# One stage for both attentions and the row phases between and behind them

## The edit

The first row phase stays a stage of its own (`first_phase`). All that lay between it and the mixture of experts becomes one block, `core_phase`, without barriers inside. Each attention is cut by query blocks 0 to 3, 4 and 5, 6 and 7, which with 8 key-value heads and two layers gives 48 sets and 640 score steps. The row work is cut into six sections (c0 for query blocks 0 to 3, 4 and 5, 6 and 7, then the same for c1). The slots of five sections are spread over stretches of score positions, and each engine does the hops of a slot after its work for the same score position (`LATER` is 0 for all). The last section runs behind the last score.

All row products share two PSUM banks, A and B, in a fixed order; before the row work begins, these two banks serve as a fourth unit bank and a third score bank. The probabilities have four buffers, where there were six. The softmax division is done for each set, by a chain of DMAs, a reciprocal on VectorE and a product on GpSimd. The queries and keys of a set are loaded three sets ahead. In the mixture of experts the shared tiles are now loaded from DRAM, transposed and split like the gathered ones.

```diff
+def first_phase(nc, name, const, v_of, io):
+    x, ident, neg_half = (const[k] for k in ("x", "ident", "neg_half"))
+    plan = Plan(range(0, 4 * NB, 4), ["first_stats"] + A_HOPS, range(NB))
...
+QUERIES = [(0, 4), (4, 6), (6, 8)]
+KINDS = len(QUERIES)
+PACKS = [[[(0, 0, 512, 0)], [(3, 384, 128, 0), (1, 128, 384, 128)], [(2, 256, 256, 0)]],
+         [[(kb, 0, 256, 0), (kb + 1, 0, 256, 256)] for kb in (0, 2)] + [[(5, 128, 128, 0), (4, 0, 256, 128)]],
+         [[(kb, 0, 256, 0), (kb + 1, 0, 256, 256)] for kb in (0, 2, 4)] + [[(7, 128, 128, 0), (6, 0, 256, 128)]]]
+DIAGONAL = [[0, 1, 2], [2], [3]]
+UNITS = [[(j, qb, k0, min(512, (qb + 1) * P - k0)) for pair in range(first, end, 2) for j in range(REP)
+          for qb in (pair, pair + 1) for k0 in range(0, (qb + 1) * P, 512)] for first, end in QUERIES]
+MAXIMA = [REP * (end - first) for first, end in QUERIES]
+SETS = KINDS * LAYERS * NKV
...
+SLOTS = 4
+P_BUFS, U_BUFS, E_BUFS = 4, 3, 2
+VALUES_AT = ((3, 7, 11), (3, 6, 10), (3, 6, 10, 14))
+OUTPUT_AT = 5
+READY_AT, SPLIT_AT, TURN_AT = (0, 0, 2), (0, 0, 4), (5, 5, 8)
...
+    places = [[] for _ in range(SCORE0[-1] + 1)]
+    first = list(range(UNIT0[2]))
+    places[0] = [("unit", u) for u in first[:24]] + [("turn", 0)] + [("unit", u) for u in first[24:]]
+    since = 0
+    for x in range(1, SETS):
+        ready, turn = (SCORE0[x - 1] + at[kind_of(x - 1)] for at in (READY_AT, TURN_AT))
+        places[turn].insert(0, ("turn", x))
+        if x >= 2:
+            gaps = [p + 1 for p in range(max(since - 1, 0), ready - 1) for _ in range(weight(p))]
+            for u in range(UNIT0[x], UNIT0[x + 1]):
+                places[gaps[(u - UNIT0[x]) * len(gaps) // (UNIT0[x + 1] - UNIT0[x])]].append(("unit", u))
+        since = ready
+    return places
...
+EARLY_U, EARLY_E = UNIT0[10], E_AT["score", SCORE0[9]]
+U_BANK, U_SINCE = ring(UNIT0[-1], EARLY_U, 1, U_BUFS)
+E_BANK, E_SINCE = ring(len(IN_E), EARLY_E, 1, E_BUFS)
...
+D_HOPS = ["d_high", "d_low", "d_project", "d_project1", "d_project2", "d_project3", "d_copy", "d_stats", "d_rstd", "d_w", "d_apply", "d_add",
+          "d_next"]
+F_HOPS = ["f_rstd", "f_w", "f_apply", "f_turn", "f_take", "f_logits", "f_max", "f_exp", "f_choose", "f_weigh",
+          "f_turn_w", "f_mix", "f_sum", "f_next", "g_rstd", "g_w", "g_apply", "g_add", "g_next"]
+M_HOPS = ["m_rstd", "m_w", "m_apply", "m_turn", "m_take", "m_logits", "m_exp", "m_choose", "m_count", "m_slot", "m_scatter"]
+P_HOPS = ["a_rstd", "a_w", "a_apply", "a_turn", "a_high", "a_low", "p_q0a", "p_q0b", "p_q0c", "p_q0d", "p_q0r", "p_q1a", "p_q1b",
+          "p_q1c", "p_q1d", "p_q1r", "p_ka", "p_kb", "p_kc", "p_kd", "p_kr", "p_va", "p_vb", "r_1", "r_2", "r_3"]
+FIRST_HOPS, LATER_HOPS = D_HOPS + F_HOPS + P_HOPS, D_HOPS + M_HOPS
+SECTIONS = [Plan((0, 9, 46, 55), FIRST_HOPS, range(0, 4)), Plan((0, 9), FIRST_HOPS, range(4, 6)),
+            Plan((0, 9), FIRST_HOPS, range(6, 8)), Plan((0, 7, 14, 21), LATER_HOPS, range(0, 4)),
+            Plan((0, 7), LATER_HOPS, range(4, 6)), Plan((0, 7), LATER_HOPS, range(6, 8))]
+SPAN = [(SCORE0[9] + 12, SCORE0[20] + 8), (SCORE0[20] + 10, SCORE0[27]), (SCORE0[27] + 2, SCORE0[35] + 8),
+        (SCORE0[35] + 10, SCORE0[41] + 8), (SCORE0[41] + 12, SCORE0[48] - 2)]
+LATER = {"PE": 0, "POOL": 0, "ACT": 0, "DVE": 0, "SP": 0}
+LAST = len(SECTIONS) - 1
...
+    places = [[] for _ in range(SCORE0[-1])]
+    for n, (start, end) in enumerate(SPAN):
+        free = [p for p in range(start, end) if p - SCORE0[set_of(p)] not in VALUES_AT[kind_of(set_of(p))]]
+        for slot in range(SECTIONS[n].slots):
+            places[free[slot * len(free) // SECTIONS[n].slots]].append((n, slot))
+    return places
...
+REGION = {"d_project": "A", "f_mix": "A", "p_va": "A", "f_turn": "B", "f_logits": "B", "f_turn_w": "B", "a_turn": "B",
+          "p_q0a": "B", "p_q1a": "B", "p_ka": "B", "m_turn": "B", "m_logits": "B", "m_count": "B"}
+IN_TURN = {region: [(n // KINDS, hop, i) for n, plan in enumerate(SECTIONS) for hop, i in plan.order()
+                    if REGION.get(hop) == region and (hop[0] != "p" or i % 2)] for region in "AB"}
...
+def core_phase(nc, const, v_of, io, moe):
...
+        psA, psB = (b.ps(f"psR{n}", [P, 512]) for n in range(2))
+        psU.append(psA)
+        psE.append(psB)
+        regions = {"A": psA[:], "B": psB[:]}
...
+        def given_back(layer, hop, i):
+            quarter = i // 2
+            return {"d_project": (s_copied, NB * layer + i + 1), "f_turn": (s_hT, i + 1), "f_logits": (s_exp, i + 1),
+                    "f_turn_w": (s_wT, i + 1), "f_mix": (s_o0, i + 1), "a_turn": (s_n_lo, i + 1),
+                    "p_q0a": (s_rope, ropes(3 * quarter + 1)), "p_q1a": (s_rope, ropes(3 * quarter + 2)),
+                    "p_ka": (s_rope, ropes(3 * quarter + 3)), "p_va": (s_v, quarter + 1), "m_turn": (s_mTc, i + 1),
+                    "m_logits": (s_ge, i + 1), "m_count": (s_place, i + 1)}[hop]
...
+            def take_den(X):
+                sp.wait_ge(s_ob, X + 1)
+                wide = queries(X) // 32
+                sp.dma_start(den[:, 0:wide], ob[X % 2][HD:P:32, 0:queries(X)]).then_inc(s_den, 16)
+            def put_rden(X):
+                sp.wait_ge(s_rden, X + 1)
+                wide = queries(X) // 32
+                sp.dma_start(io["rden"][X % 2, :, 0:queries(X)].rearrange("h (a t) -> h a t", t=wide), rden[:, 0:wide]
+                             ).then_inc(s_rden_out, 16)
+            def take_inv(X):
+                sp.wait_ge(s_rden_out, 16 * (X + 1))
+                for j in range(REP):
+                    sp.dma_start(inv[32 * j:32 * j + 32, 0:queries(X)],
+                                 io["rden"][X % 2, j:j + 1, 0:queries(X)].to_broadcast([32, queries(X)])).then_inc(s_inv, 16)
...
+            for X in range(SETS):
+                c = kind_of(X)
+                for s in range(SCORE0[X + 1] - SCORE0[X]):
+                    p = SCORE0[X] + s
+                    if s == 0 and X + 3 < SETS:
+                        load(X + 3)
+                    if p - 5 in split_at and split_at[p - 5] + 1 < len(splits):
+                        weights(split_at[p - 5] + 1)
+                    if X >= 2 and s == 2:
+                        take_inv(X - 2)
+                    if X + 1 < SETS and s == TURN_AT[c] + 1:
+                        rows(X + 1)
+                    if X >= 1 and s == OUTPUT_AT + 2:
+                        take_den(X - 1)
+                    if X >= 2 and s == 9:
+                        put_ctx(X - 2)
+                    if X >= 1 and s == 11:
+                        put_rden(X - 1)
+                    for n, (start, _) in enumerate(SPAN):
+                        if p == start - 2:
+                            attended(n // KINDS, SECTIONS[n].blocks[0])
+                            attended(n // KINDS, SECTIONS[n].blocks[1])
+                    for n, slot in SLOTS_AFTER[p - LATER["SP"]]:
...
+            def divide(X):
+                pool.wait_ge(s_inv, 16 * REP * (X + 1))
+                at = slice(0, queries(X))
+                nc.gpsimd.tensor_tensor(ob[X % 2][:, at], ob[X % 2][:, at], inv[:, at], ALU.mult).then_inc(s_on, 1)
...
+            for X in range(SETS):
+                c = kind_of(X)
+                for s in range(SCORE0[X + 1] - SCORE0[X]):
+                    p = SCORE0[X] + s
+                    if X + 1 < SETS and s == SPLIT_AT[c]:
+                        split_maxima(X + 1)
+                    if s == 0 and X >= 1:
+                        causal(X - 1, len(PACKS[kind_of(X - 1)]) - 1)
+                    elif s % REP == 0 and s // REP - 1 in DIAGONAL[c]:
+                        causal(X, s // REP - 1)
+                    if X >= 2 and s == 5:
+                        divide(X - 2)
+                    if p in split_at:
+                        split(split_at[p])
+                    for n, slot in SLOTS_AFTER[p - LATER["POOL"]]:
+                        SECTIONS[n].step(slot, parts[n // KINDS], oldest_first=False)
+            causal(SETS - 1, len(PACKS[KINDS - 1]) - 1)
+            divide(SETS - 2)
+            divide(SETS - 1)
+            for slot in range(SECTIONS[LAST].slots):
+                SECTIONS[LAST].step(slot, parts[1], oldest_first=False)
...
+                    exps(X, s)
+                    if X + 1 < SETS and s == TURN_AT[c] - 1:
+                        take_rows(X + 1)
+                    if X >= 1 and s == OUTPUT_AT:
+                        take_output(X - 1)
+                    if p in split_at:
+                        split(split_at[p])
+                    for n, slot in SLOTS_AFTER[p - LATER["ACT"]]:
+                        SECTIONS[n].step(slot, parts[n // KINDS])
+            take_output(SETS - 1)
+            for slot in range(SECTIONS[LAST].slots):
+                SECTIONS[LAST].step(slot, parts[1])
...
+            def opened(layer, hop, i):
+                turn = IN_TURN[REGION[hop]]
+                n = turn.index((layer, hop, i))
+                if n:
```

(166 more changed lines are left out.)

1483 lines of the change are left out of this document (772 added, 711 removed).

## The program it belongs to

```python
x = L0_attn_hidden_states                                  # [1, 1024, 512], float32
x = x + layernorm(attention0(layernorm(x)))                # qkv + bias, RoPE, softmax, dense + bias
x = x + layernorm(router_mix(layernorm(x)))                # softmax over 64, top 8
x = x + layernorm(attention1(layernorm(x)))                # qkv, interleaved RoPE, softmax, w_o
x = x + layernorm(moe(layernorm(x)))                       # sigmoid gate, top 4 of 16, shared expert
```

```python
scores = einsum('bqhd,bkhd->bhqk', q, k) * scale           # causal mask
probs = softmax(scores)
ctx = einsum('bhqk,bkhd->bqhd', probs, v)
```

## The kernel as it stood

| | |
|---|---|
| time, median of 3 runs | 1299.68 us (1296.47 to 1302.01) |
| the profiled execution, time and span | 1288.83 us, 1286.4 us |
| TensorE products busy | 997.1 us (78%) |
| VectorE busy | 803.0 us (62%) |
| ScalarE busy | 628.9 us (49%) |
| GpSimd busy | 391.5 us (30%) |
| DMA traffic | 128.34 MB, mean 100 GB/s |

### Profiler output for the unedited kernel

How to read it: one execution, slowest core, us unless ns; L and a number is a source line. 1 busy time by engine, 2 the same in 40 slices (tenths; PEclk the granted TensorE clock), 3 DMA queues, 4 the chain that set the end, 5 groups by cost and what they waited for, 6 DMA issues and landing times. The chain is left out here.

```text
span 1286.4 us, 20612 instructions
## 1 busy us (share of the span) xinstructions
PE 997.1 (78%) x6918; PEld 668.3 (52%) x6918; DVE 803.0 (62%) x1740; ACT 628.9 (49%) x1218; POOL 391.5 (30%) x566
## 2 busy tenths in 40 slices
PE   0968999999716998499999996356199999998920
PEld 0863444444214578434444431245199888988920
DVE  2658888887024788398888850367326565665636
ACT  2320677777712444117777775233136665666611
POOL 2341222112203454302112221156311444544423
PEclk9985999999956799759999999677599999999965
DMA  5136122100062102551320001341145777777453
GB/s 190 46 94 108 37 44 56 29 14 10 12 208 64 34 13 62 113 91 22 59 47 10 12 10 27 107 88 32 58 148 185 251 226 230 255 244 251 158 211 133
DMA packets 82183, 128.34 MB, mean 100 GB/s; under 512 B 21483, under 2 KB 54251, under 8 KB 77108
## 3 DMA queue, kind: packets, MB, share of 16 engines
q1 hardware_dynamic: 72756, 105.22, 29.4%
q0 software_dynamic: 9344, 22.07, 5.3%
HBM read 101.52 MB, written 30.57 MB: 103 GB/s over the span
## 5 line engine op out<-in xcount | busy, mean ns | idle before, releaser
L1075 DVE TENSOR_REDUCE b_mraw<-b_psU 128x1 f32<-128x512 f32 (+3 forms) x768 | 368.0, 548 | 83.3 <-PE b_psU L1101 50.3
L1057 ACT ACTIVATE b_pt<-b_psE 128x512 f32<-128x512 f32 (+1 forms) x640 | 307.8, 566 | 127.5 <-PE b_psE L1114 124.6
L1098 PE MATMUL b_psU<-b_k,b_q 96*128 96x512 bf16 (+3 forms) x768 | 250.3, 358 | 45.2 <-DMA b_k<-k_parts_scratch 32.0
L1114 PE MATMUL b_psE<-b_q,b_k 99*128 99x512 bf16 (+3 forms) x768 | 220.2, 329 | 8.8 <-ACT b_pt L1057 3.4
L1004 POOL TENSOR_SCALAR_AFFINE_SELECT b_pt<-b_pt 128x512 f32<-128x512 f32 (+1 forms) x96 | 76.0, 792 | 353.9 <-DVE b_nm L1079 177.4
L1134 PE MATMUL b_psO<-b_pt,v 128*32 128x512 f32 (+3 forms) x1536 | 145.2, 495 | 1.4 <-POOL b_pt L1004 0.9
L1098 PEld LDWEIGHTS b_psU<-b_k,b_q 96*128 96x128 bf16 x768 | 76.6, 101 | 125.8 <-DVE b_mraw L1075 72.0
L1114 PEld LDWEIGHTS b_psE<-b_q,b_k 99*128 99x128 bf16 x768 | 70.2, 98 | 108.2 <-ACT b_pt L1057 61.6
L1549 PE MATMUL m_psG<-m_x_hi,m_gu_hi 128*128 128x256 f32 x416 | 120.6, 290 | 0.0
L1549 PE MATMUL m_psG<-m_x_hi,m_gu_lo 128*128 128x256 f32 x416 | 118.4, 285 | 0.0
L1549 PE MATMUL m_psG<-m_x_lo,m_gu_hi 128*128 128x256 f32 x416 | 118.3, 284 | 0.0
(11 more groups left out here) (261 smaller groups left out, 1873.9 us busy)
## 6 DMA issues: line engine op xcount, KB each, us to landing
m_raw_gu<-in_gu SPq DMA_DIRECT2D x27, 1024.0 KB, 4.9
m_raw_dn<-in_dn SPq DMA_DIRECT2D x27, 512.0 KB, 4.4
b_q<-q_parts_scratch SPq DMA_DIRECT2D x16, 384.0 KB, 7.3
b_q<-q_parts_scratch SPq DMA_DIRECT2D x16, 256.0 KB, 7.9
ctx_scratch<-b_ob SPq DMA_DIRECT2D x128, 32.0 KB
c_inv<-rden_scratch SPq DMA_DIRECT2D x64, 64.0 KB
c_ctx_raw<-ctx_scratch SPq DMA_DIRECT2D x16, 256.0 KB, 3.6
q_parts_scratch<-a_piece SPq DMA_DIRECT2D x24, 128.0 KB
```

What stands on the lines that cost most here:

```text
L1057: nc.scalar.activation(pt[x % P_BUFS][:, j, 0:width], psE[(REP * x + j) % E_BUFS][:, 0:width], ACT.Exp, scale=scale).then_inc(s_p, 1)
L1075: nc.vector.tensor_reduce(at, psU[u % U_BUFS][:, 0:nk], AX.X, ALU.max).then_inc(s_max, 1)
L1098: last = nc.tensor.matmul(out[:, 0:nk], q[0:STACK, g * REP + j, qb * P:(qb + 1) * P], k[0:STACK, g, k0:k0 + nk], start=True, stop=not diag ...
L1114: last = nc.tensor.matmul(psE[x % E_BUFS][:, col:col + w], k[rows, g, kb * P:(kb + 1) * P], q[rows, g * REP + j, q0:q0 + w], start=True, s ...
```

## Measured

The edit cost 7.1% of the run time.

The kernel after took 1393.09 us (median of 4 runs, 1381.70 to 1396.61), the kernel before beside it 1298.08 us. The ratio is 1.0712, with a 95% interval of 1.0645 to 1.0780: the change made the kernel slower. The profiled execution has a span of 1394.9 us.

The account below looks back on a forecast made before the run. TensorE was taken to bound the attention. Lead 20, score steps 448, row products 120, tail 65 and stalls 120 us gave 773 us against 832; 1299.7 - 59 + 10 gave about 1250 us, range 1190 to 1315.

Parts of the forecast that it names:

- the 773 us that were forecast for it: From the first unit matmul to the MoE's first up matmul: 773 us after the change, against 832 us before.
- the busy time of the score steps: In the merged attention: 640 score steps at 0.70 us, 448 us, with row products and stalls added separately.
- a division priced at nothing in them: Softmax division: only the last set's divide chain was named, within the 65 us behind the last score.
- 120 us of row products at the full clock: Row work beside the score steps: some 146 us in the old row phases, about 120 us at the full clock.
- the lump for idle time: In the score steps: 120 us allowed for stalls, giving 1.07 us for a step in the mean.
- the 65 us for the tail: Behind the last score: the last two blocks and the last set's divide chain, 65 us as an estimate.
- Stalls at the handovers: In steps with row work: every hop waits for another engine at the same score position; within the 120 us for stalls.
- The scarce banks: In steps with row work: three unit banks, two score banks and two row-product banks, within the 120 us for stalls.
- The prediction's gain: In the row phases: one stage can fill TensorE's idle time and the drains around it; 773 us against 832.
- the lead: Before the first score: a lead of units, 20 us as an estimate.
- the mixture of experts: In the MoE: four more turns and splits and a later first tile cost about 10 us.
- The other way the time could end: Costlier handovers: a mean step of 1.20 us, stage 853 us, kernel 1331 us; slower had chance 0.15.

## Looking back

### Why the prediction was wrong

The prediction said 1250 us, faster by 50 us; measured were 1393.09 us, slower by 7.1%.

**The main cause.** The merged stage took 928 us for the 832 us of the separate phases, and two properties of it are worth those 97 us. The first is the softmax division done anew for each of 48 sets, by loads, a reciprocal, a store, four loads and a product on GpSimd: with that chain left out and the outputs undivided the stage took 861 us, 67 us less. The second is that each engine does its row step at the same score position: with TensorE's row hops one position later and nothing else changed the stage took 897 us, 31 us less. With both together it took 830 us, so their gains add. This does not mean that the division was free before: the kernel before divides too, once per phase, at a price that no run measured. It says that without the chain and the lockstep the merged stage would only have come level, 57 us short of the 773 us that were forecast for it.

**The step that failed: the busy time of the score steps, and a division priced at nothing in them.** The prediction took the score steps of the old attention at 0.70 us each, 448 us, added 120 us of row products at the full clock and 120 us for stalls: 688 us, 1.07 us for a step. Measured were 828 us, 1.29 us for a step. The sum implies how TensorE was to spend this time: at its 95% share in the old attention it would be busy for 546 us and idle for 142 us (an estimate from these figures). Measured were 683 us busy and 145 us idle. So the lump for idle time came out, and the miss of 140 us is almost all TensorE's busy time, which also holds short gaps between products, since the profile models where a product ends.
- The row products took 187 us of TensorE in the steps, where 120 us was allowed. They did not run at the full clock, and the stretches that the sum was read from had left some of them out: between 360 and 515 us the old kernel was busy with them for 117 us, between 352 and 540 us for 129 us.
- The other 70 us, by subtraction, lie in the attention's own products. The queries are cut into 256-column pieces: 1280 score products for 768 and 2304 value records for 1536, busy 24 and 28 us longer over the same columns. The Trainium skill says in "Perfetto Trace Analysis", section "Matmuls", that larger matmuls are more efficient than smaller ones; these figures point the same way, but no run shows it by itself, for the unit products, 768 of the same sizes in both kernels, are busy 16 us longer as well.
- The granted clock over the score steps was 0.89, a mean between the two levels of 1.2 and 2.4 GHz, where the old attention had 1.00. With the division out and TensorE's hops later it was 0.94, and TensorE was busy for 658 us and idle for 87 us. So part of the busy time is itself a consequence of the waits; how much the clock, the pieces and the row work each cost was not separated.
- The division chain stood in the sum only behind the last score, in the 65 us for the tail, and was given no price in the steps. 53 of its 67 us lie there, 33 us of them idle time of TensorE and 20 us its busy time. GpSimd waited 225.7 us in all for the reciprocals, with causal masks and norm scalars behind it in its order. Loading the reciprocals ahead of the nine or six stack loads in the DMA queue cut that wait to 78.7 us and the time by only 7 us: SyncE then waited 64.8 us for the reciprocals to be stored, for 6.0 us, and TensorE waited 13.9 us for the stack loads behind them. Which part of the chain costs how much was not separated.

**Stalls at the handovers were foreseen and priced in a lump.** This term had the right mechanism. TensorE's waits ahead of row products were 64.2 us, and 14.9 us with its hops one position later; of the 49 us saved, 25 came back as waits for a free score bank (30.4 to 55.0 us). TensorE's idle time in the steps fell by 22 us and, at a granted clock of 0.92, its busy time by 11 us; the kernel's time fell by 31 us. That the lump met the idle time almost exactly is partly luck: it was allowed for stalls at the handovers and the banks, and the division's waits are in what was measured.

**The scarce banks matter, but less than they seem to from outside.** The prediction named the two score banks and three unit banks as a reason for stalls. In the old kernel the same numbers of banks and probability buffers cost 84 us (1382.87 us), 61 us of them by the third score bank alone (1361.01 us). Inside the merged stage, in six sets without row work and without the division, one unit bank and one score bank fewer cost 0.06 us for a step (60.6 us for 56.6 us), half of the 0.12 us there, though there the probability buffers went from six to four as well. A unit bank given to the scores left the time at 1394.23 us. The price over all 640 steps of the stage was not shown.

**Idle time was not filled.** The prediction's gain rested on filling the idle and slow row phases. TensorE idled for 171 us in the old stretch and for 211 us in the new one: the idle time moved from the phases' ends into the steps (145 us). With the division out and TensorE's hops later it fell to 138 us, so that then some 33 us were filled, and TensorE's longer busy time (692 us for 661 us) took them back. The tail of two blocks behind the last score took 82 us where 65 us was said; TensorE's longest wait there, 23.3 us, was for the last set's outputs to come back through DRAM, and without the division it was 7.7 us and the tail 68 us.

**What was right:** the lead (18 us for 20 us) and the mixture of experts (11 us more for 10 us, for four more transposed and split tiles).

**The other way the time could end** was named, handovers that cost more, with a step of 1.20 us and 1331 us, and slower was given 15%. The measured step went beyond it, and the handovers alone are not why: one position of offset was worth 31 us.

### What to carry to other kernels

When phases are merged to fill idle time, count what the merging adds per piece (smaller products, a chain through DRAM for each set, buffers given away) beside the idle time that it should fill: here the additions took all of it. Price the busy time of the bottleneck engine anew, too: it was the part of this sum that fell short, 546 us for 683 us. A chain that passes through several engines and DRAM holds up what stands behind each of its links: here it was masks behind the product on GpSimd, and, with the loads moved ahead, stack loads behind the store on SyncE. Moving one link in its queue moved the wait and gained 7 us; leaving out the chain gained 67 us. A chain started early enough to hold up neither was not tried. Engines that run a step apart may take up shared work a step apart as well: one position of offset for TensorE was worth 31 us.

### What the runs showed of the hardware

SyncE's time to issue DMAs is a resource of its own: nine stack loads took 6.1 us to issue, 0.42 to 1.0 us each. The Trainium skill says in "Perfetto Trace Analysis", section "What 'DMA-bound' means", that a DMA-bound kernel can be bound on the sequencer of the engine that issues; here the issue of the loads delayed a chain of small DMAs in one stretch (165.65 to 171.71 us), and no run shows that issuing alone bounds this kernel. A third PSUM bank for scores was worth 61 us over 640 steps in a kernel whose TensorE was 95% busy in the steady stretch of its first attention (180.60 of 190 us).
